# All TensorE work of a causal-attention and FFN-gate kernel on half the partitions

## The edit

A unit becomes two key blocks of one head: block `jb` of even number lies on partitions 0 to 63 of `kT`, of odd number on 64 to 127 (the columns of Wk are permuted on the host for this, and the copy out of the K banks is changed). So Q of each head is needed on both halves: after each Q group two DMAs copy `qT` across. Every AV matmul is cut into two over 64 partitions each, writing to a bank each; VectorE adds the two banks (`reduce_sum`) at the end of each head. Each group of Q, V and FFN becomes 32 matmuls of 64 partitions and 256 columns, and takes both `pm` banks, so no group starts before VectorE has emptied the one before. Quantised tokens are transposed in halves. There are 6 `eT` buffers in place of 9, the number of units stays 576, each exp covers as many elements in all, and the factor 0.125 moves into the exp. The order of the first three tiles' statistics changes slightly.

```diff
-NE = 9
+NE = 6
+NQ = 5
-LAG, HOLD = 3, 4
+LAG, HOLD = 3, 1
...
-        self.units = [(c, P, jb) for c in range(NC) for P in range(NPAIR) for jb in range(4 * c + 4)]
+        self.units = [(c, h, w) for c in range(NC) for h in range(NH) for w in range(2 * c + 2)]
...
+    def pieces(self, u):
+        c, h, w = self.units[u]
+        if w < 2 * c:
+            return ((2 * w, 0, 0), (2 * w + 1, 0, 512))
+        if w == 2 * c:
+            return ((4 * c, 0, 0), (4 * c + 3, 384, 128))
+        return ((4 * c + 1, 128, 0), (4 * c + 2, 256, 256))
...
             while credit > 0.0:
                 if not open_group:
+                    if now["end"] > u - 2:
+                        break
...
+                for r in (0, 64):
+                    s.dma_start(out=qT[64 - r:128 - r, 1, p, :], in_=qT[r:r + 64, 0, p, :]).then_inc(s_qsw[p], 16)
...
-                v.tensor_copy(kd[:, :, :, 2 * i:2 * i + 2], kbank(i).rearrange(
-                    "p (m q d) -> p q d m", m=2, q=NPAIR)).then_inc(s_sca, 1)
+                v.tensor_copy(kT[:, :, 2 * i:2 * i + 2], kbank(i).rearrange(
+                    "p (m a) -> p a m", m=2)).then_inc(s_sca, 1)
...
-                v.reciprocal(linv[:], Ov[:, :, :, 64]).then_inc(s_li, 1)
+                v.reduce_sum(oS[n % 2][:].rearrange("p t e -> p (t e)"),
+                             O[:, :, 0:260].rearrange("p r n -> p n r"), AX.X).then_inc(s_O, 1)
+                v.wait_ge(s_O, n + 1)
+                v.reciprocal(linv[n % 2][:], oS[n % 2][:, :, 64]).then_inc(s_li, 1)
...
+                v.tensor_tensor(att[c][:, :, 64 * h:64 * h + 64], oS[n % 2][:, :, 0:64],
+                                linv[n % 2][:].unsqueeze(2).to_broadcast([128, 4, 64]),
+                                ALU.mult).then_inc(s_att, 1)
...
+        def group(e, left, right):
+            half, k = e[-2:]
+            b, n = plan.bank(*e[:-2]), plan.nth(*e[:-2])
+            if half == 1 and k == 0:
+                t.wait_ge(s_half1, 2 * n + 2)
+            for r in (0, 1):
+                g = r ^ half ^ n % 2
+                ins = t.matmul(pm[:, g, 0:256], left[64 * r:64 * r + 64],
+                               right[64 * r:64 * r + 64, 256 * g:256 * g + 256],
+                               start=(half == 0 and k == 0), stop=(half == 1 and k == 7),
+                               skip_group_check=True)
...
-                for h in (0, 1):
-                    ins = t.matmul(sT[u % 2][:, 512 * h + o:512 * h + 512],
-                                   kT[64 * h:64 * h + 64, P, 128 * jb:128 * jb + 128],
-                                   qT[64 * h:64 * h + 64, P, o:512], start=True, stop=True)
+                for jb, o, base in plan.pieces(u):
+                    r = jb % 2
+                    at = 32 * h + 2 * (jb // 2)
+                    ins = t.matmul(sT[u % 2][:, base + o:base + 512],
+                                   kT[64 * r:64 * r + 64, at:at + 2, :].rearrange("p a m -> p (a m)"),
+                                   qT[64 * r:64 * r + 64, int(r != h % 2), p, o:512], start=True, stop=True)
...
-                for h in (0, 1):
-                    for it in range(max(0, diagonal(u)), 4):
-                        ins = t.matmul(
-                            O[:, 512 * h + 65 * it:512 * h + 65 * it + 65],
-                            eT[u % NE][:, 512 * h + 128 * it:512 * h + 128 * it + 128],
-                            v_aug[:, jb, 2 * P + h, :],
+                for jb, o, base in plan.pieces(u):
+                    for it in range(o // 128, 4):
+                        for r in (0, 1):
+                            ins = t.matmul(
+                                O[:, r, 65 * it:65 * it + 65],
+                                eT[u % NE][64 * r:64 * r + 64, base + 128 * it:base + 128 * it + 128],
+                                v_aug[64 * r:64 * r + 64, jb, h, :],
```

More of the change, by code:

```diff
@@ L17 @@
 NPAIR = 4
+NH = 8
 TC = 512
@@ L43, in __init__ @@
         self.seq = []
-        self.units = [(c, P, jb) for c in range(NC) for P in range(NPAIR) for jb in range(4 * c + 4)]
-        self.group = {(c, P): n for n, (c, P) in enumerate((c, P) for c in range(NC) for P in range(NPAIR))}
+        self.units = [(c, h, w) for c in range(NC) for h in range(NH) for w in range(2 * c + 2)]
+        self.group = {(c, h): n for n, (c, h) in enumerate((c, h) for c in range(NC) for h in range(NH))}
         self.ends = {}
-        for u, (c, P, jb) in enumerate(self.units):
-            self.ends[c, P] = u
+        for u, (c, h, w) in enumerate(self.units):
+            self.ends[c, h] = u
         self.first_part()
@@ L55, in __init__ @@
             kind = e[0]
-            if kind in ("q", "f", "v") and e[-1] < 7:
+            if kind in ("q", "f", "v") and e[-2:] != (1, 7):
                 continue
-            key = e[:-1] if kind in ("q", "f", "v") else e
+            key = e[:-2] if kind in ("q", "f", "v") else e
             for name in (kind,) + (("bank",) if kind in ("q", "f", "v", "xt") else ()) + (
-                    ("gate",) if kind in ("gt", "gm", "out") else ()):
+                    ("gate",) if kind in ("gt", "gm", "out") else ()) + (
+                    ("nth",) if kind in ("q", "f", "v") else ()):
                 self.place[name, key] = count.get(name, 0)
                 count[name] = count.get(name, 0) + 1
+            if kind == "xt":
+                self.place["turned", key] = count.get("nth", 0) % 2
     def at(self, *key):
@@ L68, in bank, with nth, turned @@
         return self.place["bank", key]
+    def pieces(self, u):
[5 more added lines that the diff above has]
+        return ((4 * c + 1, 128, 0), (4 * c + 2, 256, 256))
+    def nth(self, *key):
+        return self.place["nth", key]
+    def turned(self, n):
+        return self.place["turned", ("xt", n)]
     def gate(self, *key):
@@ L120, in fillers @@
             for f in range(NPAIR):
[L121 to L124, removed]
+                by = min(at[c, 2 * f, 0] - 5, at[c, 0, 2 * c + 1] if f else NU)
+                before = NPAIR * c + f - NQ
+                after = self.ends[before // NPAIR, 2 * (before % NPAIR) + 1] if before >= 0 else -1
+                groups.append({"e": ("q", c, f), "w": 16.0, "by": by, "after": after})
             for j in range(4):
-                groups.append({"e": ("v", 4 * c + j), "w": 8.0, "by": at[c, 0, 4 * c + j], "after": -1})
-        dues = [at[c, 0, 0] + 4 * (4 * c + 4) * (j + 1) // FFN[c] - 4 for c in range(NC) for j in range(FFN[c])]
+                by = at[c, 0, 2 * c + (j in (1, 2))]
+                groups.append({"e": ("v", 4 * c + j), "w": 16.0, "by": by, "after": -1})
+        dues = [at[c, 0, 0] + NH * (2 * c + 2) * (j + 1) // FFN[c] - 4 for c in range(NC) for j in range(FFN[c])]
         for n, by in enumerate(dues):
-            after = self.ends[self.token(n) // 4, NPAIR - 1] + LAG if n >= 4 else -1
+            after = self.ends[self.token(n) // 4, NH - 1] + LAG if n >= 4 else -1
             groups.append({"e": ("xt", n), "w": 2.0, "by": by - 6, "after": -1})
-            groups.append({"e": ("f", n), "w": 8.0, "by": by, "after": after})
+            groups.append({"e": ("f", n), "w": 16.0, "by": by, "after": after})
         groups.sort(key=lambda g: g["by"])
@@ L137, in second_part @@
         NU = len(units)
[L138 to L141, removed]
+        room = [1.0 if w < 2 * c else 0.6 for c, h, w in units]
         groups = self.fillers()
@@ L147, in second_part @@
         outs = []
-        now = {"u": -1, "ffn": -1}
+        now = {"u": -1, "end": -9}
         def later_upto(upto):
@@ L195, in begin @@
             else:
-                open_group.extend(e + (k,) for k in range(8))
+                open_group.extend(e + (half, k) for half in (0, 1) for k in range(8))
         def step():
             e = open_group.pop(0)
-            if e[0] == "f" and e[2] == 7:
+            if e[0] == "f" and e[2:] == (0, 7):
                 all_later(("th", "gate"))
@@ L203, in step @@
             if e[0] == "xt":
+                now["end"] = now["u"]
                 prepare(e[1] + 1)
-            elif e[-1] == 7:
-                have.add(e[:-1])
+            elif e[-2:] == (1, 7):
+                have.add(e[:-2])
+                now["end"] = now["u"]
                 if e[0] == "f":
@@ L242, in av @@
         def av(u):
-            c, P, jb = units[u]
-            if P == 0:
-                demand(("v", jb))
+            c, h, w = units[u]
+            if h == 0:
+                for jb, o, base in self.pieces(u):
+                    demand(("v", jb))
             seq.append(("av", u))
[L247 to L250, removed]
+            if w == 2 * c + 1:
+                for f in range(NPAIR):
+                    demand(("q", c, f))
+                seq.append(("no", self.group[c, h]))
+                if c == NC - 1 and h % 2:
+                    outs.append(h // 2)
                     flush()
@@ L257, in second_part @@
         credit = 0.0
```

(117 more changed lines are left out.)

95 lines of the change are left out of this document (46 added, 49 removed).

## What the kernel has to compute

```python
xn = layernorm(x)                                  # x: (4, 4096, 1024) float32
q, k, v = split(xn @ qkv_weights)                  # 16 heads of 64
# q, v: reshape(B, S, H, 64), then (B, H, S, 64)
# k: transpose of (B, S, H, 64) to (B, H, 64, S), then RESHAPED to (B, H, S, 64)
a = softmax(causal(einsum('aib,ajb->aij', q, k) / 8))
s = einsum('aij,ajb->aib', a, v)                   # -> (B, S, 1024)
x_q = clip(round(xn / (amax(|xn|) / 127)), -128, 127)
g = silu((x_q @ weight_q.T) * x_scale * weight_scale + bias)
out = x + s * g
```

## The kernel as it stood

| | before |
|---|---|
| median of 3 runs | 729.55 us (729.53 to 730.36) |
| the profiled execution: its own time, its span | 728.11 us, 726.5 us |
| span of the 8 cores | 720.9 to 726.5 us |
| TensorE (PE) busy | 604.0 us (83%), 7588 matmuls |
| ScalarE (ACT) busy | 575.0 us (79%), of which exp 507.1 us in 576 |
| VectorE (DVE) busy | 336.4 us (46%) |
| GpSimd (POOL) busy | 235.0 us (32%) |
| chain that ended last | PE 36%, ACT 29%, issue 19%, DMA 7% |
| mean granted TensorE clock, core 6 | 0.992 |

### One profiled run, no edit

How to read it: one execution, slowest core, us unless ns; L and a number is a source line. 1 busy time by engine, 2 the same in 40 slices (tenths; PEclk the granted TensorE clock), 3 DMA queues, 4 the chain that set the end, 5 groups by cost and what they waited for, 6 DMA issues and landing times.

```text
span 726.5 us, 20091 instructions; the slowest of 8 cores (720.9 to 726.5 us)
## 1 busy us (share of the span) xinstructions
PE 604.0 (83%) x7588; PEld 337.4 (46%) x7680; DVE 336.4 (46%) x609; ACT 575.0 (79%) x659; POOL 235.0 (32%) x346
## 2 busy tenths in 40 slices
PE   0799888998889888888889887888888889787773
PEld 0687773444434444444444443444444444443342
DVE  2687654432441544155561645554544545445332
ACT  2565531678788888887898998989989989899993
POOL 3476541211310332033340424232234222333322
PEclk9999999999999999999999999999999999999998
DMA  8779932000000011002130121221111221322120
GB/s 250 219 172 258 246 110 88 1 32 2 31 31 1 28 33 60 1 28 90 60 116 31 60 89 59 74 99 64 60 60 60 77 89 69 109 68 88 32 88 30
DMA packets 26237, 57.43 MB, mean 79 GB/s; under 512 B 2336, under 2 KB 9504, under 8 KB 26144
## 3 DMA queue, kind: packets, MB, share of 16 engines
q1 hardware_dynamic: 22592, 52.44, 22.3%
q0 software_dynamic: 3120, 3.15, 2.9%
q10 hardware_dynamic: 432, 0.56, 0.4%
HBM read 49.32 MB, written 8.39 MB: 79 GB/s over the span
## 4 chain that ended last, share of the span: by engine, by line
PE 36%; ACT 29%; issue 19%; DMA 7%; POOL 4%; DVE 3%; SPq 0%; POOLq 0%; ACTq 0%; DVEq 0%
ACT eT L649 28%; PE sT L747 11%; PE O L767 11%; DMA xst<-x 7%; PE pm L708 4%; PE pm L731 4%; PE pm L719 4%; PE sT L687 2%; ACT th L643 1%; DVE bnst L528 1%; POOL xnb L490 1%; POOL rstd L481 1%; POOL z L499 1%; POOL eT L505 1%; DVE xqT L562 0%
## 5 line engine op out<-in xcount | busy, mean ns | idle before, releaser
L649 ACT ACTIVATE eT<-sT 128x1024 bf16<-128x1024 f32 (+1 forms) x576 | 507.1, 959 | 86.3 <-PE sT L747 84.2
L747 PE MATMUL sT<-qT,kT 64*128 64x512 bf16 (+3 forms) x1152 | 200.1, 366 | 72.8 <-ACT eT L649 66.2
L767 PE MATMUL O<-v_aug,eT 128*128 128x65 bf16 x4224 | 175.3, 194 | 3.7 <-POOL eT L505 3.6
L767 PEld LDWEIGHTS O<-v_aug,eT 128*128 128x128 bf16 x4224 | 143.9, 98 | 66.9 <-issue 65.0
L747 PEld LDWEIGHTS sT<-qT,kT 64*128 64x128 bf16 x1152 | 59.9, 93 | 220.5 <-issue 214.4
L505 POOL TENSOR_SCALAR_AFFINE_SELECT eT<-eT 128x256 bf16<-128x256 bf16 x128 | 53.5, 432 | 184.4 <-ACT eT L649 183.2
L499 POOL TENSOR_TENSOR z<-z,biaB 128x512 f32<-128x512 f32 x32 | 44.4, 1387 | 144.9 <-DVE z L581 141.9
L518 POOL TENSOR_TENSOR xnT<-xnT,xres 128x512 f32<-128x512 f32 x32 | 41.4, 1293 | 114.4 <-DVE xnT L590 102.3
L687 PE MATMUL sT<-Wk,xnT 128*64 128x256 bf16 x1024 | 64.2, 280 | 5.8 <-ACT xnT L637 5.7
L708 PE MATMUL pm<-Wv,xnT 128*128 128x512 bf16 x229 | 64.9, 383 | 1.8 <-issue 0.6
L731 PE MATMUL pm<-w8s,xqT 128*128 128x512 bf16 x217 | 62.2, 379 | 4.6 <-DVE xqT L562 2.6
(11 more groups left out here) (40 smaller groups left out, 396.5 us busy)
## 6 DMA issues: line engine op xcount, KB each, us to landing
xst<-x SPq DMA_DIRECT2D x32, 512.0 KB, 11.3
x<-x SPq DMA_DIRECT2D x32, 512.0 KB, 3.6
xres<-xr SPq DMA_DIRECT2D x32, 256.0 KB, 2.8
out<-xnT SPq DMA_DIRECT2D x32, 256.0 KB, 2.0
Wq<-wk SPq DMA_DIRECT2D x2, 512.0 KB, 9.0
w8s<-wk SPq DMA_DIRECT2D x2, 512.0 KB, 11.2
Wv<-wv POOLq DMA_DIRECT2D x1, 1024.0 KB, 24.4
Wq<-wq POOLq DMA_DIRECT2D x1, 1024.0 KB, 35.6
```

Source lines behind the costliest of these rows:

```text
L649: a.activation(eT[u % NE][:].rearrange("p (b n) -> p b n", b=2)[:, :, o:512], sT[u % 2][:].rearrange("p (b n) -> p b n", b=2)[:, :, o:512] ...
L747: ins = t.matmul(sT[u % 2][:, 512 * h + o:512 * h + 512], kT[64 * h:64 * h + 64, P, 128 * jb:128 * jb + 128], qT[64 * h:64 * h + 64, P, o: ...
L767: ins = t.matmul(O[:, 512 * h + 65 * it:512 * h + 65 * it + 65], eT[u % NE][:, 512 * h + 128 * it:512 * h + 128 * it + 128], v_aug[:, jb, ...
```

## Timing with the edit

The kernel now needs 7.3% more time.

The kernel took 784.06 us (781.64 to 805.65) against 729.95 us of the kernel before in the same session: a ratio of 1.073, with a 95% interval of 1.0701 to 1.0758. It is slower, by some 53 us. The execution of 805.65 us ran in a slower state, with the granted clock of one die at 0.84 to 0.85, and is left out of the ratio.

A forecast was written before the change was run, and what follows sets the result against it. Behind 125 us, ScalarE's exps and TensorE's late delivery of their scores were taken to bound the kernel. 729.5 us less 40 of ScalarE idle time plus 18 for the heads' ends gave about 708 us, range 672 to 750.

The forecast's parts named there:

- the waits inside each group and the single pair of pm banks are mostly covered by AV and scores: Q, V and FFN groups on halves: their added waits are mostly hidden behind AV and scores; no cost was given.
- ScalarE sets the most that can come back: Second part: exps stay as many and as large; of 600 us ScalarE idles about 80, some 40 expected back.
- The changes between halves and whole, 0.2 to 0.4 us in two units: TensorE's two changes per two units between half and all partitions disappear, saving 0.2 to 0.4 of about 2.05 us.
- The other sign: Before the scores, TensorE's weight load stands 0.42 us for nothing seen, taken as time the change removes.
- AV in twice the matmuls: the column time stays: AV's sixteen matmuls take 0.66 us; doubled, their column time stays if two halves run beside each other.
- The rival of the prediction: Number of small matmuls sets TensorE's rate: AV costs 0.5 us more in two units, kernel about 750 us; slower had 0.33.
- The ends of the heads, 15 to 20 us: VectorE ends 64 heads instead of 32 pairs, 0.7 us per bank sum; perhaps 0.3 us a head, 15 to 20 us.

## Afterwards

### Why the prediction was wrong

**The main cause.** The prediction was 708 us; the kernel took 784. The Q, V and FFN groups cost more on halves of the partitions: with them over all 128 partitions again, in alternating banks, and all else of the change kept, the kernel took 749.4 us in place of 784.1 (ratio 1.0251 in place of 1.073), so they are 35 of the 53 us. Of these, 12.5 us are the rule that a group starts only when VectorE has emptied the one before (761.3 us with whole groups under that rule), and 22.4 us are the halves themselves. Both parts are differences of measured ratios, each known to some 2 to 4 us.

**The step that failed: "the waits inside each group and the single pair of pm banks are mostly covered by AV and scores".** They were put at nothing, and they cost the 35 us. Where groups stand back to back one took 1.73 us from start to start before and takes 3.20 us now. TensorE drains and waits for itself in the middle (65 such waits, 10.8 us in all, 56 of them ahead of 340 us), and waits 0.94 us for VectorE at the end. The column time hadn't changed; the overlap had. Scores and AV did cover part of the wait for VectorE. With 4 score and 20 AV matmuls between groups it is 2.57 us from group to group with whole groups in alternating banks, 2.83 with whole groups under the changed rule, and 3.21 on halves. So 0.26 us a group is left of the wait for the bank, but 0.38 us for the halves, as early on no score or AV stands inside most groups to cover their middle. For the some 58 groups ahead of unit 128 this makes an estimate of 15 and 22 us. The prediction named both waits and gave neither a price.

Not isolated within the halves are TensorE's idle times for "issue", in which the trace shows nothing that it waits for. On the profiled core they come to 14 us beside 2.8 us with whole groups under the same bank rule, on the other cores of the changed kernel to 5 to 11 us. One of 3.4 us stands in the middle of a group. The changed kernel also has 117 packets of instruction fetches in place of 97, but that the fetches make those waits wasn't tried.

The Trainium skill, TensorEngine Tiling (Array Packing), Gotcha 1, says that different row tiles can't access one PSUM bank at the same time and that software must see to it; the kernel does so with the wait in the middle of each group, when the halves swap banks, 10.8 us of idle time in the trace. No run here leaves that wait out.

**Missed: the first scores wait for copies.** Q of each head now has to be copied to the other partitions by DMA, and with nothing else queued ahead TensorE stood 4.96 and 3.22 us for the first two, and then ran at half its clock until about 127 us (mean grant 0.66 over 105 to 130 us). With one more Q group and two V groups moved ahead of the first scores the kernel took 768.4 us in place of 784.1, by the ratios 14.6 us, nearly twice the waits themselves. The clock is the likely reason for the rest, as argued from the cores: over 100 to 145 us seven cores had 0.92 to 1.00 of it in place of 0.66 to 0.89. The slowest core had 0.81 both times and was ahead by 3.4 us at the ninth exp, where the median core was ahead by some 10. How that core gained the rest of its 10.9 us (of span) is not shown; its idle times for "issue" behind 130 us are 4 us in place of 14. The prediction didn't look at this edge at all. The three parts were measured on two different kernels; if they add, 12.5 + 22.4 + 14.6 = 49.5 us of the 53 are named, and the 4 us left stay open. Six eT buffers in place of nine and the smaller hold of AV (1 in place of 4) are in every run and have no price, nor has the changed order with whole groups and no waits for copies.

**"ScalarE sets the most that can come back", and 40 us of it.** The ceiling was read right, but as one number for the whole second part. TensorE sets the pace up to about 340 us, as the plan has 465 of its 768 steps of Q, V and FFN ahead of unit 128, and ScalarE behind. Late, ScalarE did rise from 91% to 96% busy between 500 and 600 us; early, between 130 and 300 us, it fell from 139.4 to 82.9 us of work. A saving on TensorE counts only in the stretch where TensorE is late, and there the new waits fell.

**The changes between halves and whole, 0.2 to 0.4 us in two units.** The size is at the low end of this. With AV on halves it starts 0.22 us behind the scores, over all partitions 0.32 us: 0.10 us for each change, 0.2 us for the two in two units. The Trainium skill, TensorEngine Tiling (Array Packing), Key Properties, says that changing the tiling mode drains TensorE. The trace fits this, with 0.10 us beside it. The other sign, the 0.42 us "for nothing that is seen" ahead of the scores' weights, was misread. It is idle time of the weight load alone, and TensorE's matmuls run through it in the kernel before, up to the scores at 602.89:

```profile
602.37 0.59 PE L719 MATMUL pm<-xnT,Wq 128*128 128x512 bf16 x2
```

Idle time of 0.32 to 0.37 us ahead of the same load stands in the changed kernel at 500 to 503 us too, where nothing changes between halves and whole. That removing these changes brings 40 us back was not shown by any run.

**AV in twice the matmuls: the column time stays.** Right: 16 on halves take 0.41 us, 8 whole ones 0.42 us, and undoing this part alone, with the groups whole, moved nothing (749.2 against 749.4 us). The rival of the prediction, a rate set by the number of small matmuls, fails for AV. Its 750 us lay nearer the result than the forecast, as it also had a cost for the groups.

**The ends of the heads, 15 to 20 us.** The length of VectorE's sum of the two banks was right (698 ns measured, 0.7 us forecast), the price was not: TensorE waited for it three times, 1.6 us in all.

**The order alone doesn't explain it.** The changed plan lets no group start before two units have passed since the last one, but lets the work that is due pile up meanwhile, and so sets 389 steps before unit 96 where the old plan had 245. It looks like the cause of ScalarE's early hunger, and it does decide where the time is lost. With the pile capped (252 steps there), the window of 200 to 300 us fills up (83% busy in place of 55%) and the kernel is slower, 791.2 us in place of 784.1; with whole groups likewise, 773.2 in place of 749.4. TensorE's work is only moved, and the tighter spacing adds waits for the quantised tokens of up to 3.8 us. The five longest, 3.1 to 3.8 us, each have a stretch at half clock beside them. How a better spacing would do, and what the changed order costs against the old one, wasn't measured.

### What to carry to other kernels

- When an operation is cut into parts that run side by side, price the synchronisation that the cut needs before the streaming: here a swap of banks in the middle and a shared pair of banks made a group of 1.73 us one of 3.20 us back to back, with the same columns streamed. Work that stands between groups covers a wait at their ends, and not one in their middle.
- A starved engine in one window isn't proof that the order is at fault. Move the work and see whether the sum moves; here the window filled up and the end came later.
- A new transfer ahead of the first use of an engine's input needs other work queued behind it. Waits of 8.2 us cost 14.6 us, and on seven of the eight cores the clock fell less once they were gone.

### What the runs showed of the hardware

- A change of TensorE between halves and all of the partitions cost 0.10 us (0.32 against 0.22 us from scores to AV).
- To swap the banks of two halves in the middle of a group cost 0.38 us a group (3.21 against 2.83 us from group to group, with scores and AV between).
- Pairs of matmuls on the two halves run fully side by side even at 65 columns: 16 took 0.41 us, 8 over 128 partitions 0.42 us.
- After TensorE had stood still from 107.7 to 112.7 us its granted clock was 0.50 until about 127 us; behind a wait of 3.76 us it was 0.50 over 494 to 500 us. The mean on the profiled core was 0.992 before, 0.967 changed, and 0.946 in the slowest kernel, which had most such waits.
- With 14464 in place of 7588 matmuls the trace has 117 in place of 64 packets of instruction fetches, and idle times of TensorE up to 3.4 us that no semaphore explains; the kernel before had none over 0.3 us, and the one with groups and AV whole had 64 packets and none over 0.2 us. That the one makes the other is not shown.
